# Weights in the slot rows, weighted evictions and whole-chunk additions in a decoder layer with a mixture of experts

## The chip, the cores and the metric

One core of one Trainium2 chip. The metric is the device time of one execution in microseconds (us), median of three runs; the profile comes from an execution of its own.

## The reference, cut to what matters

A decoder layer on 4 x 1024 tokens of width 256, in float32: linear attention, cross attention, and then this feed-forward part. There are 16 experts of inner width 128, two per token, and a shared branch of inner width 704.

```python
shared = silu(x @ shared_w_gate.T) * (x @ shared_w_up.T) @ shared_w_down.T
shared = shared * sigmoid(x @ shared_gate_w.T)
probs = softmax(x @ gate_w.T)
rw, sel = top_k(probs, 2)
rw = rw / rw.sum(axis=-1, keepdims=True)
combine[n, sel] = rw                                  # (tokens, experts)
g, h = split(einsum('nd,edf->nef', x, w_gate_up))
expert_out = einsum('nef,efd,ne->nd', silu(g) * h, w_down, combine)
out = residual + expert_out + shared
```

## The kernel before

Tokens stand in 8 chunks of 4 tiles of 128 tokens; X holds all of them in SBUF, 256 values per tile and partition. After the attention stages the router gives each token two slots; GpSimd scatters the normed rows, each with its output row and the code of its first expert, into `slots_x` in DRAM, while PE works on the shared branch of chunks 1 to 5. Then come 80 slot tiles: load, transpose, expert matmuls, copy out of PSUM by ScalarE, and a scatter of the unweighted outputs to `rows_y`, two rows per token. The shared branch of chunks 6 and 7 comes last. Beside it VectorE does two things in program order: the products and splits that the shared branch's down matmuls wait for (`hid_s`), and the additions of the weighted expert rows to X (`combine`), three tiles after each of the six steps of a chunk. `shared_out(7)` waits for all of those additions, and each chunk's store waits for its own.

Of the kernel before, what the change touches and what calls it, by code (L numbers as in the profile page):

```python
# [9 lines left out]
ALU = mybir.AluOpType  # L10
ACT = mybir.ActivationFunctionType
AX_X = mybir.AxisListType.X

P = 128
B, L, D = 4, 1024, 256
# [3 lines left out]
T = B * L // P  # L19
# [10 lines left out]
NF = len(SF)  # L30
SW = (NF - 1) * P
assert 2 * SF[-1] == P
XW = D + 2
NZ = 12
CB = 6


CS = 3
# [18 lines left out]
def wait(eng, sem, value):  # L57

    if not (isinstance(value, int) and value <= 0):
        eng.wait_ge(sem, value)  # L60


def decoder_layer(nc, x, ctxT, wqT, bq, wkT, bk, wvT, bv, woT, bo, orfT,
# [5 lines left out]
    with ExitStack() as ctx:  # L69
        def sb(name, shape, dt=F32):  # L70
            return ctx.enter_context(nc.sbuf_tensor(name, shape, dt))[tuple(slice(None) for _ in shape)]

        def sem(name):
            return ctx.enter_context(nc.semaphore(name))
# [19 lines left out]
        LNB = sb("LNB", [P, 2])  # L94
        SMX = sb("SMX", [P, 3, TPC])
        LOG = sb("LOG", [P, T, E + 1])
        RW = sb("RW", [P, 2, T])
        SIG = sb("SIG", [P, T])
        SLOT = sb("SLOT", [P, 2, T], I32)
        EID = sb("EID", [P, ST], I32)  # L100
        ECODE = sb("ECODE", [P, ST])
        YROW = sb("YROW", [P, T + 4])
        DESTF = sb("DESTF", [P, 8])
        DEST = sb("DEST", [P, 8], I32)
        SMALL = sb("SMALL", [P, 9, T])
        DESC = sb("DESC", [P, E])
# [119 lines left out]
        GE = ARENA[:, 0:ST * E].rearrange("p (s e) -> p s e", e=E)  # L226

        XE = XN3[:, 0:4 * XW].rearrange("p (b d) -> p b d", b=4)
        XET = XN3[:, 1040:1552].rearrange("p (b d) -> p b d", b=2)
        ESIL = XN3[:, 1552:1808].rearrange("p (b d) -> p b d", b=2)  # L230
        HE = XN3[:, 1808:2064].rearrange("p (b d) -> p b d", b=2)
# [16 lines left out]
        def logit_view(bank):  # L248
# [55 lines left out]
        x_hi_rdy, x_lo_rdy = sem("x_hi_rdy"), sem("x_lo_rdy")  # L304
        h_hi, h_lo = sem("h_hi"), sem("h_lo")
        xe_in = [sem(f"xe_in{k}") for k in range(4)]
        e_t, e_tev, e_w, e_gu, e_silu, e_h, e_dn, e_yev, e_row, e_dest = (
            sem(n) for n in ("e_t", "e_tev", "e_w", "e_gu", "e_silu", "e_h", "e_dn", "e_yev", "e_row", "e_dest"))
        ye_out = [sem(f"ye_out{k}") for k in range(4)]
        yg_in = [sem(f"yg_in{c}") for c in range(CH)]  # L310
        comb1, comb = sem("comb1"), sem("comb")
        stored = sem("stored")
        warm = sem("warm")
        passed = sem("passed")
# [22 lines left out]
        def _(sp):  # L337
# [40 lines left out]
                zero(c + NZ - CH)  # L378
            with sp.Fori(0, CH) as d:
                sp.wait_ge(ln[2][4], TPC * (d + 1))  # L380
                sp.dma_start(XN3T[:, bass.ds(TPC * d, TPC), 0:D], XN3C).then_inc(xn3_save, 16)
                sp.wait_ge(t3_a, 2 * d + 2)
                sp.dma_start(XT[:, :, bass.ds(d * CT, CT)], X3T).then_inc(x3t_save, 16)

# [11 lines left out]
            def load(s, k):  # L396

                wait(sp, e_t, s - 3)
                wait(sp, e_dest, s - 3)
                sp.dma_start(XE[:, k % 4, :], slots_x[bass.ds(s * P, P), :]).then_inc(xe_in[k % 4], 16)  # L400

# [8 lines left out]
            for c in range(CH):  # L410
                sp.dma_start(YG[c], per_token[:, TPC * c:TPC * c + TPC, :, :]).then_inc(yg_in[c], 16)
            for c in range(CH):
                sp.wait_ge(comb, TPC * (c + 1))
                sp.wait_ge(s_res, TPC * (c + 1))
                sp.dma_start(tok(out, c), X[:, TPC * c:TPC * c + TPC, :]).then_inc(stored, 16)
            sp.wait_ge(stored, 16 * CH)
# [3 lines left out]
        def _(pool):  # L420
# [89 lines left out]
            pool.wait_ge(slots_rdy, 1)  # L510
            pool.wait_ge(zeroed, 16 * NZ)
            pool.wait_ge(xn3_save, 16 * CH)
            for t in range(T):
                for j in range(2):
                    pool.indirect_dma_start(slots_x, bass.IndirectOffsetOnAxis(ap=SLOT[:, j, t:t + 1], axis=0),  # L515
                                            XN3T[:, t, :], None).then_inc(sc, 16)

            for s in range(ST):
                pool.wait_ge(e_dest, s + 1)
                pool.wait_ge(e_yev, s + 1)  # L520
                pool.indirect_dma_start(rows_y, bass.IndirectOffsetOnAxis(ap=DEST[:, s % 8:s % 8 + 1], axis=0),  # L521
                                        YE[:, s % 4, :], None).then_inc(ye_out[s % 4], 16)


        @block.scalar
        def _(act):
# [200 lines left out]
            def copy_y(s, k, n):  # L727
                act.wait_ge(e_dn, s + 1)
                wait(act, ye_out[k % 4], 16 * n)
                act.copy(YE[:, k % 4, :], pO[k % 2][:, 0:D]).then_inc(e_yev, 1)  # L730

            for s in range(8):
                copy_xt(s, s)
# [18 lines left out]
        def _(pe):  # L752
# [440 lines left out]
            def tx(s, k, n):  # L1193
                pe.wait_ge(xe_in[k % 4], 16 * (n + 1))
                wait(pe, e_tev, s - 1)
                for h in range(KD):
                    last = pe.transpose(pT[k % 2][:, h * P:h * P + P], XE[:, k % 4, h * P:h * P + P], IDENT[:, :])  # L1197
                last.then_inc(e_t, 1)

            def gu(s, k):  # L1200
# [42 lines left out]
        def _(dve):  # L1243
# [258 lines left out]
            def step(ins):  # L1502

                steps[0] += 1
                ins.then_inc(rt, 1)
                dve.wait_ge(rt, steps[0])
# [41 lines left out]
            def weights():  # L1548

                step(dve.tensor_tensor(SUM, M1, M2, ALU.add))  # L1550
                step(dve.reciprocal(RSUM, SUM))
                step(dve.tensor_tensor(RW[:, 0, :], M1, RSUM, ALU.mult))
                step(dve.tensor_tensor(RW[:, 1, :], M2, RSUM, ALU.mult))
                step(dve.memset(CUM[0][:, 0:16, :], 0.0))
                step(dve.memset(CUM[1][:, 0:16, :], 0.0))
                step(dve.memset(TMP[3][:, 64:128], 0.0))
                step(dve.tensor_copy(XN3T[:, :, D], YROW[:, 0:T]))
                step(dve.tensor_copy(XN3T[:, :, D + 1], PK1))

            tot = CUM[1]  # L1560

# [23 lines left out]
            def slots():  # L1585

                step(dve.tensor_tensor(te(4), tot[:, 15:47, :], pT[0][:, :].rearrange("p (t e) -> p t e", e=E), ALU.add))
                step(dve.tensor_tensor(te(4), te(4), TMP[3][:, None, 144:160].to_broadcast((P, T, E)), ALU.add))
                for j in range(2):
                    step(dve.tensor_tensor(te(0), te(1 + j), te(4), ALU.mult))  # L1590
                    step(dve.tensor_reduce(SMALL[:, 7 + j, :], te(0), AX_X, ALU.add))
                step(dve.tensor_copy(SLOT[:, 0, :], SMALL[:, 7, :]))
                dve.tensor_copy(SLOT[:, 1, :], SMALL[:, 8, :]).then_inc(slots_rdy, 1)  # L1593

            def tile_experts():

                ends = end[0][:, None, 8:24].to_broadcast((P, ST, E))
                step(dve.tensor_tensor(GE, IOTA[:, :, None].to_broadcast((P, ST, E)), ends, ALU.is_ge))
                step(dve.tensor_reduce(TMP[0][:, 0:ST], GE, AX_X, ALU.add))
                step(dve.tensor_scalar(ECODE[:, :], TMP[0][:, 0:ST], float(E - 1), -1.0, ALU.min, ALU.mult))  # L1600
                step(dve.tensor_scalar(ECODE[:, :], ECODE[:, :], float(E), None, ALU.add))

                dve.tensor_scalar(EID[:, :], TMP[0][:, 0:ST], float(E - 1), float(EW), ALU.min, ALU.mult).then_inc(eid_rdy, 1)

# [54 lines left out]
            def dest(s, k, n):  # L1659

                dve.wait_ge(xe_in[k % 4], 16 * (n + 1))
                wait(dve, ye_out[k % 4], 16 * (n - 1))
                dve.scalar_tensor_tensor(DESTF[:, k:k + 1], XE[:, k % 4, D + 1:D + 2], ECODE[:, bass.ds(s, 1)], XE[:, k % 4, D:D + 1],
                                         ALU.is_equal, ALU.add).then_inc(e_row, 1)
                dve.wait_ge(e_row, s + 1)
                dve.tensor_scalar(DEST[:, k:k + 1], DESTF[:, k:k + 1], YROW[:, T + k % 4:T + k % 4 + 1], None, ALU.max).then_inc(e_dest, 1)  # L1666

            dve.wait_ge(ld_exp, 16 * 3)
            dve.wait_ge(sc, 16 * 2 * T)
# [12 lines left out]
            hidden(ST - 1, ST - 1)  # L1682


            def combine(t):
                dve.wait_ge(yg_in[t // TPC], 16)
                for j in range(2):
                    if j:
                        dve.wait_ge(comb1, t + 1)
                    dve.scalar_tensor_tensor(X[:, t, :], YG[t // TPC][:, t % TPC, 1 - j, :], RW[:, j, t:t + 1], X[:, t, :],  # L1690
                                             ALU.mult, ALU.add).then_inc(comb if j else comb1, 1)

            dve.wait_ge(s_res, TPC * CB)
            tiles = 0
            for u in range(CB, CH):
                for f in range(NF):

                    first = tiles
                    pair = max(0, min(T, 3 * (NF * (u - CB) + f) - 3) - tiles)
                    hid_s(u, f, (lambda t=first: combine(t)) if pair else (lambda: None))  # L1700
                    for t in range(first + 1, first + pair):
                        combine(t)
                    tiles += pair
                    if f == 2 and u < CH - 1:
                        split_x(u + 1)
                while u == CH - 1 and tiles < T:
                    combine(tiles)
                    tiles += 1
                dve.wait_ge(comb, tiles)
                shared_out(u)  # L1710


# [36 lines left out]
```

## Time and profile before

| what | value |
|---|---|
| time, median of 3 (range) | 725.94 us (725.75 to 726.66) |
| the profiled execution's own time, its span | 728.25 us, 726.5 us |
| PE busy, whole span | 92% |
| DVE busy, whole span | 58% |
| PE busy, 690 to 727 us | 26.75 of 37 us, granted clock 0.88 |
| DVE busy, 690 to 727 us | 31.68 of 37 us |
| one slot tile's matmuls on the chain of waits, at 664 us | 0.22 + 0.89 + 0.43 = 1.54 us |
| ACT per slot tile: copy in, silu, copy out | 0.377 + 0.278 + 0.373 us |
| DVE product and split of one `hid_s` step | 0.684 + 0.691 us |
| loads of the expert rows issued | 671.45 to 675.4 us |
| first `combine` on DVE | starts at 676.56 us |

The table is read by stage: PE is busy nearly throughout, except in the last 37 us, where DVE is the busier engine. In the chain of waits each line has the start in the span, the length and the work that was waited for.

### The profile page before, as it was taken

The page shows a single profiled execution, that of the slowest core. Times are in us where ns is not written, and L with a number is a line of the kernel's source. Part 1 is how long each engine was busy: PE and PEld are TensorE (multiplying, and loading weights), DVE is VectorE, ACT ScalarE, POOL GpSimd, SP SyncE. Part 2 cuts the span into 40 slices and gives each one's busy share as a digit, 9 for nine tenths or more (in the row PEclk, how much of TensorE's full clock was granted, in tenths as well). Part 3 has the DMA queues.
Part 4 walks back from the last instruction along what each step waited for, and adds up shares of the span by engine and source line. Part 5 has one row for each costly group of instructions (what it writes and reads, how often), then busy time and mean ns, then how long its engine had stood idle before and what let it go on. Part 6 is the DMA issues. An engine that isn't in the chain of part 4 may idle for free.

```text
span 726.5 us, 16412 instructions
## 1 busy us (share of the span) xinstructions
PE 669.6 (92%) x5918; PEld 527.0 (73%) x5919; DVE 420.3 (58%) x1084; ACT 295.2 (41%) x625; POOL 245.2 (34%) x261
## 2 busy tenths in 40 slices
PE   4899999986799999997979999999999999999994
PEld 2688888872457677775666555788888888888884
DVE  3555555424567667784422875454455655654898
ACT  1144444445456555541232411224345555555321
POOL 3011233100104422344123007777425665665000
PEclk9999999997799999998989999999999999999997
DMA  7952111100001011110011007822225554553952
GB/s 259 327 238 92 58 48 48 48 4 1 1 0 58 14 49 59 59 59 28 31 59 58 1 0 245 307 103 102 89 67 160 160 160 151 166 162 109 403 190 102
DMA packets 43855, 77.61 MB, mean 107 GB/s; under 512 B 7648, under 2 KB 32032, under 8 KB 42784
## 3 DMA queue, kind: packets, MB, share of 16 engines
q1 hardware_dynamic: 35920, 57.69, 23.0%
q0 software_dynamic: 6912, 18.95, 7.3%
q8 instruction: 31, 0.51, 0.3%
q10 hardware_dynamic: 976, 0.33, 0.2%
q14 instruction: 16, 0.13, 0.1%
HBM read 34.86 MB, written 33.70 MB: 94 GB/s over the span
## 4 chain that ended last, share of the span: by engine, by line
PE 84%; DVE 7%; POOL 2%; issue 2%; ACT 2%; DMA 1%; DVEq 0%; SPq 0%; POOLq 0%; ACTq 0%
PE pO L754 26%; PE pK L754 22%; PE pF L754 19%; PE pT L754 10%; PE pT L1197 3%; PE pT L942 2%; POOL ARENA L488 2%; DVE X L1690 2%; PE pT L774 1%; ACT ARENA L590 1%; DMA ARENA<-in_xwvT 1%; DVE ln_st L1248 1%; DVE ARENA L1365 1%; DVE ARENA L1362 1%; DVE ARENA L1371 1%
## 5 line engine op out<-in xcount | busy, mean ns | idle before, releaser
L521 POOL DMA_INDIRECT rows_y<-XN,DEST x80 | 80.7, 1009 | 71.2 <-DVE DEST L1666 65.0
L437 POOL TENSOR_SCALAR ln_ve<-ln_mv 128x4 f32<-128x4 f32 x24 | 5.6, 231 | 258.1 <-DVE ln_mv L1252 257.0
L754 PE MATMUL pK<-XN 128*128 128x128 f32 x640 | 85.2, 276 | 1.5 <-DVE XN L1652 1.5
L515 POOL DMA_INDIRECT slots_x<-XN,SLOT x64 | 64.5, 1007 | 63.5 <-DVE SLOT L1593 44.3
L754 PE MATMUL pO<-SPLIT 128*128 128x256 f32 (+2 forms) x456 | 74.4, 311 | 5.6 <-DVE SPLIT L1497 3.9
L754 PEld LDWEIGHTS pK<-XN 128*128 128x128 f32 x640 | 77.8, 192 | 2.1 <-DVE XN L1652 1.7
L754 PE MATMUL pT<-SPLIT 128*128 128x256 f32 (+1 forms) x480 | 75.6, 311 | 0.0
L754 PEld LDWEIGHTS pT<-SPLIT 128*128 128x128 f32 x480 | 66.1, 194 | 11.0 <-issue 6.1
L754 PEld LDWEIGHTS pO<-SPLIT 128*128 128x128 f32 (+1 forms) x456 | 64.7, 192 | 12.7 <-DVE SPLIT L1497 4.5
L658 ACT ACTIVATE WQO<-pK 128x512 f32<-128x512 f32 (+1 forms) x48 | 28.4, 595 | 62.4 <-PE pK L754 62.3
L754 PE MATMUL pO<-ARENA,XN 128*128 x160 | 47.9, 381 | 0.3 <-DVE XN L1657 0.3
L1657 DVE TENSOR_TENSOR XN<-XN,pK 128x128 f32<-128x128 f32 x80 | 23.1, 288 | 41.8 <-ACT XN L725 36.8
L754 PE MATMUL pK<-SPLIT 128*128 128x512 f32 x180 | 47.2, 397 | 0.0
L699 ACT CAST SPLIT<-WQO 128x512 fp32r<-128x512 f32 (+1 forms) x30 | 18.6, 621 | 64.4 <-DVE WQO L1493 64.4
L488 POOL TENSOR_SCALAR ARENA<-X,ln_mv,ln_rstd 128x256 f32<-128x256 f32 x32 | 39.4, 1243 | 1.9 <-POOL ln_rstd L439 1.9
L1652 DVE COPY XN<-ARENA 128x512 f32 x80 | 33.8, 422 | 8.5 <-issue 8.5
L754 PE MATMUL pF<-SPLIT 128*128 128x512 f32 x150 | 38.2, 390 | 0.0
L1248 DVE BATCH_NORM_STATS2 ln_st<-X 128x6 f32<-128x256 f32 (+1 forms) x96 | 33.7, 413 | 7.1 <-DMA X<-in_x 4.6
L725 ACT ACTIVATE XN<-pK 128x128 f32<-128x128 f32 x80 | 22.2, 278 | 37.9 <-PE pK L754 37.9
L754 PEld LDWEIGHTS pK<-SPLIT 128*128 128x128 f32 x180 | 32.3, 189 | 6.5 <-issue 0.3
L1197 PE MATMUL pT<-IDENT,XN 128*128 128x128 f32 x160 | 30.9, 276 | 5.3 <-issue 5.3
L730 ACT COPY XN<-pO 128x256 f32<-128x256 f32 x80 | 29.8, 373 | 14.6 <-PE pO L754 14.6
(222 smaller groups left out, 1385.3 us busy)
## 6 DMA issues: line engine op xcount, KB each, us to landing
slots_x<-ARENA SPq DMA_DIRECT2D x12, 860.0 KB, 5.7
XN<-slots_x SPq DMA_DIRECT2D x80, 129.0 KB, 2.1
X<-in_x SPq DMA_DIRECT2D x8, 512.0 KB, 5.7
XN<-ARENA SPq DMA_DIRECT2D x8, 512.0 KB, 3.3
XT<-ARENA SPq DMA_DIRECT2D x8, 512.0 KB, 3.1
ARENA<-in_wgu SPq DMA_DIRECT2D x2, 2048.0 KB, 16.4
XN<-rows_y SPq DMA_DIRECT2D x4, 1024.0 KB, 8.3
ARENA<-rows_y SPq DMA_DIRECT2D x4, 1024.0 KB, 16.8
```

Of the source, the lines that this page charges most:

```text
L488: pool.tensor_scalar(XN3C[:, j, :], X[:, bass.ds(TPC * e + j, 1), :].rearrange("p j d -> p (j d)"), mv[:, j, 0:1], rs[:, j:j + 1], ALU.sub ...
L515: pool.indirect_dma_start(slots_x, bass.IndirectOffsetOnAxis(ap=SLOT[:, j, t:t + 1], axis=0), XN3T[:, t, :], None).then_inc(sc, 16)
L521: pool.indirect_dma_start(rows_y, bass.IndirectOffsetOnAxis(ap=DEST[:, s % 8:s % 8 + 1], axis=0), YE[:, s % 4, :], None).then_inc(ye_out[s ...
L658: act.activation(SIL[f % 2][P - SF[f]:P, :], pK[f % 2][0:SF[f], :], ACT.Silu).then_inc(silu_rdy, 1)
L699: act.copy(r32(HTH[f % 3][0:SF[f], :]), SIL[f % 2][0:SF[f], :]).then_inc(h_hi, 1)
L725: act.activation(ESIL[:, k % 2, :], pK[k % 2][:, 0:FF], ACT.Silu).then_inc(e_silu, 1)
L730: act.copy(YE[:, k % 4, :], pO[k % 2][:, 0:D]).then_inc(e_yev, 1)
L754: return pe.matmul(out_, lhsT, rhs, start=start, stop=stop, **kw)
L1197: last = pe.transpose(pT[k % 2][:, h * P:h * P + P], XE[:, k % 4, h * P:h * P + P], IDENT[:, :])
L1248: dve.bn_stats(st[:, j, :], X[:, TPC * c + j, :]).then_inc(ln[n][0], 1)
L1652: dve.tensor_copy(WE[:, k % 2, :], ARENA[:, bass.ds(w, KD * 2 * FF)]).then_inc(e_w, 1)
L1657: dve.tensor_tensor(HE[:, k % 2, :], ESIL[:, k % 2, :], pK[k % 2][:, FF:2 * FF], ALU.mult).then_inc(e_h, 1)
```

## The change

The two routing weights go into columns of the row that is scattered: a row has 260 values, with (output row, weight) ahead of the 256 features for the first choice and behind them for the second, and each scatter writes the 258 values that belong to its choice. ScalarE scales each expert output by its slot's weight as it copies it out of PSUM. `combine` then has no weights: DVE adds a whole chunk (128 x 1024) at a time, twice for chunks 0 to 4 and once for chunks 5 to 7, whose two rows GpSimd adds to each other first. The additions are given to the steps of chunks 6 and 7 by the list `share`.

```diff
-XW = D + 2
-NZ = 12
+XW = D + 4
+NZ = 13
+CP = 3
...
+            pairs_x = slots_x.rearrange("r (q a) -> (r q) a", a=2)
...
-                    pool.indirect_dma_start(slots_x, bass.IndirectOffsetOnAxis(ap=SLOT[:, j, t:t + 1], axis=0),
-                                            XN3T[:, t, :], None).then_inc(sc, 16)
+                    pool.indirect_dma_start(pairs_x, bass.IndirectOffsetOnAxis(ap=SLOT[:, j, t:t + 1], axis=0),
+                                            XN3T[:, t, 2 * j:2 * j + D + 2], None).then_inc(sc, 16)
...
+            for c in range(CH - CP, CH):
+                pool.wait_ge(yg_in[c], 16)
+                pool.tensor_tensor(YG[c][:, :, 0, :], YG[c][:, :, 0, :], YG[c][:, :, 1, :], ALU.add).then_inc(y_sum, 1)
...
-                act.copy(YE[:, k % 4, :], pO[k % 2][:, 0:D]).then_inc(e_yev, 1)
+                act.wait_ge(e_wgt, s + 1)
+                act.activation(YE[:, k % 4, :], pO[k % 2][:, 0:D], ACT.Copy, scale=WGT[:, k % 8:k % 8 + 1]).then_inc(e_yev, 1)
...
-                dve.scalar_tensor_tensor(DESTF[:, k:k + 1], XE[:, k % 4, D + 1:D + 2], ECODE[:, bass.ds(s, 1)], XE[:, k % 4, D:D + 1],
-                                         ALU.is_equal, ALU.add).then_inc(e_row, 1)
-                dve.wait_ge(e_row, s + 1)
-                dve.tensor_scalar(DEST[:, k:k + 1], DESTF[:, k:k + 1], YROW[:, T + k % 4:T + k % 4 + 1], None, ALU.max).then_inc(e_dest, 1)
+                head, tail = XE[:, k % 4, 0:2], XE[:, k % 4, D + 2:XW]
+                dve.tensor_tensor(WGT[:, k:k + 1], head[:, 1:2], tail[:, 1:2], ALU.add).then_inc(e_wgt, 1)
+                dve.scalar_tensor_tensor(DEST[:, k:k + 1], head[:, 0:1], tail[:, 0:1], YROW[:, T + k % 4:T + k % 4 + 1],
+                                         ALU.add, ALU.max).then_inc(e_dest, 1)
...
-            def combine(t):
-                dve.wait_ge(yg_in[t // TPC], 16)
-                for j in range(2):
-                    if j:
-                        dve.wait_ge(comb1, t + 1)
-                    dve.scalar_tensor_tensor(X[:, t, :], YG[t // TPC][:, t % TPC, 1 - j, :], RW[:, j, t:t + 1], X[:, t, :],
-                                             ALU.mult, ALU.add).then_inc(comb if j else comb1, 1)
+            def combine(c, w):
+                dve.wait_ge(yg_in[c], 16)
+                xc = X[:, TPC * c:TPC * c + TPC, :]
+                if c >= CH - CP:
+                    dve.wait_ge(y_sum, c - (CH - CP) + 1)
+                if w:
+                    dve.wait_ge(comb1, c + 1)
+                dve.tensor_tensor(xc, xc, YG[c][:, :, w, :], ALU.add).then_inc(comb1 if w == 0 and c < CH - CP else comb, 1)
...
+            sums = [(c, w) for c in range(CH) for w in range(2 if c < CH - CP else 1)]
+            share = (0, 0, 1, 1, 1, 1, 2, 1, 2, 1, 2, 1)
...
-                    pair = max(0, min(T, 3 * (NF * (u - CB) + f) - 3) - tiles)
-                    hid_s(u, f, (lambda t=first: combine(t)) if pair else (lambda: None))
-                    for t in range(first + 1, first + pair):
-                        combine(t)
+                    n = share[NF * (u - CB) + f]
+                    hid_s(u, f, (lambda i=done: combine(*sums[i])) if n else (lambda: None))
+                    for i in range(done + 1, done + n):
+                        combine(*sums[i])
```

## Rows read from the trace of the kernel before

**Rows 1.** Chain of waits, 655 to 727 us: start, length, what (us).

```profile
691.11 3.05 PE pO L754 x24
...
701.98 0.41 DVE X L1690
...
722.60 0.78 DVE X L1471 x2
```

**Rows 2.** Chain of waits, 400 to 727 us: shared branch of chunk 5.

```profile
509.09 3.05 PE pO L754 x24
...
529.01 4.55 PE pO L754 x36
```

**Rows 3.** Groups by shape: operation xcount | busy us, mean ns | idle before.

```profile
L448 POOL TENSOR_TENSOR X<-X,BOR 128x1024 f32 x6 | 14.3, 2376 | 0.0
...
L1690 DVE SCALAR_TENSOR_TENSOR X<-ARENA,RW,X 128x256 f32<-128x256 f32 x32 | 14.8, 482 | 0.6
...
L1481 DVE TENSOR_TENSOR SPLIT<-XT,SPLIT 128x1024 fp32r<-128x1024 f32 x5 | 6.1, 1224 | 0.0
```

More of the change, by code:

```diff
@@ L96, in decoder_layer @@
         LOG = sb("LOG", [P, T, E + 1])
-        RW = sb("RW", [P, 2, T])
         SIG = sb("SIG", [P, T])
@@ L100, in decoder_layer @@
         EID = sb("EID", [P, ST], I32)
-        ECODE = sb("ECODE", [P, ST])
         YROW = sb("YROW", [P, T + 4])
-        DESTF = sb("DESTF", [P, 8])
+        WGT = sb("WGT", [P, 8])
         DEST = sb("DEST", [P, 8], I32)
@@ L228, in decoder_layer @@
         XE = XN3[:, 0:4 * XW].rearrange("p (b d) -> p b d", b=4)
+        assert 4 * XW == 1040
         XET = XN3[:, 1040:1552].rearrange("p (b d) -> p b d", b=2)
@@ L306, in decoder_layer @@
         xe_in = [sem(f"xe_in{k}") for k in range(4)]
-        e_t, e_tev, e_w, e_gu, e_silu, e_h, e_dn, e_yev, e_row, e_dest = (
-            sem(n) for n in ("e_t", "e_tev", "e_w", "e_gu", "e_silu", "e_h", "e_dn", "e_yev", "e_row", "e_dest"))
+        e_t, e_tev, e_w, e_gu, e_silu, e_h, e_dn, e_yev, e_wgt, e_dest = (
+            sem(n) for n in ("e_t", "e_tev", "e_w", "e_gu", "e_silu", "e_h", "e_dn", "e_yev", "e_wgt", "e_dest"))
         ye_out = [sem(f"ye_out{k}") for k in range(4)]
         yg_in = [sem(f"yg_in{c}") for c in range(CH)]
-        comb1, comb = sem("comb1"), sem("comb")
+        y_sum, comb1, comb = sem("y_sum"), sem("comb1"), sem("comb")
         stored = sem("stored")
@@ L380, in _ @@
                 sp.wait_ge(ln[2][4], TPC * (d + 1))
-                sp.dma_start(XN3T[:, bass.ds(TPC * d, TPC), 0:D], XN3C).then_inc(xn3_save, 16)
+                sp.dma_start(XN3T[:, bass.ds(TPC * d, TPC), 2:2 + D], XN3C).then_inc(xn3_save, 16)
                 sp.wait_ge(t3_a, 2 * d + 2)
@@ L398, in load @@
                 wait(sp, e_t, s - 3)
+                wait(sp, e_wgt, s - 3)
                 wait(sp, e_dest, s - 3)
@@ L412, in _ @@
             for c in range(CH):
-                sp.wait_ge(comb, TPC * (c + 1))
+                sp.wait_ge(comb, c + 1)
                 sp.wait_ge(s_res, TPC * (c + 1))
@@ L1196, in tx @@
                 for h in range(KD):
-                    last = pe.transpose(pT[k % 2][:, h * P:h * P + P], XE[:, k % 4, h * P:h * P + P], IDENT[:, :])
+                    last = pe.transpose(pT[k % 2][:, h * P:h * P + P], XE[:, k % 4, 2 + h * P:2 + h * P + P], IDENT[:, :])
                 last.then_inc(e_t, 1)
@@ L1551, in weights @@
                 step(dve.reciprocal(RSUM, SUM))
-                step(dve.tensor_tensor(RW[:, 0, :], M1, RSUM, ALU.mult))
-                step(dve.tensor_tensor(RW[:, 1, :], M2, RSUM, ALU.mult))
+                step(dve.tensor_tensor(XN3T[:, :, 1], M1, RSUM, ALU.mult))
+                step(dve.tensor_tensor(XN3T[:, :, D + 3], M2, RSUM, ALU.mult))
                 step(dve.memset(CUM[0][:, 0:16, :], 0.0))
@@ L1556, in weights @@
                 step(dve.memset(TMP[3][:, 64:128], 0.0))
-                step(dve.tensor_copy(XN3T[:, :, D], YROW[:, 0:T]))
-                step(dve.tensor_copy(XN3T[:, :, D + 1], PK1))
+                step(dve.tensor_copy(XN3T[:, :, 0], YROW[:, 0:T]))
+                step(dve.tensor_scalar(XN3T[:, :, D + 2], YROW[:, 0:T], 1.0, None, ALU.add))
             tot = CUM[1]
@@ L1591, in slots @@
                     step(dve.tensor_reduce(SMALL[:, 7 + j, :], te(0), AX_X, ALU.add))
-                step(dve.tensor_copy(SLOT[:, 0, :], SMALL[:, 7, :]))
-                dve.tensor_copy(SLOT[:, 1, :], SMALL[:, 8, :]).then_inc(slots_rdy, 1)
+                step(dve.tensor_scalar(SLOT[:, 0, :], SMALL[:, 7, :], float(XW // 2), None, ALU.mult))
+                dve.tensor_scalar(SLOT[:, 1, :], SMALL[:, 8, :], float(XW // 2), 1.0, ALU.mult, ALU.add).then_inc(slots_rdy, 1)
             def tile_experts():
@@ L1599, in tile_experts @@
                 step(dve.tensor_reduce(TMP[0][:, 0:ST], GE, AX_X, ALU.add))
-                step(dve.tensor_scalar(ECODE[:, :], TMP[0][:, 0:ST], float(E - 1), -1.0, ALU.min, ALU.mult))
-                step(dve.tensor_scalar(ECODE[:, :], ECODE[:, :], float(E), None, ALU.add))
                 dve.tensor_scalar(EID[:, :], TMP[0][:, 0:ST], float(E - 1), float(EW), ALU.min, ALU.mult).then_inc(eid_rdy, 1)
@@ L1682, in _ @@
             hidden(ST - 1, ST - 1)
-            def combine(t):
-                dve.wait_ge(yg_in[t // TPC], 16)
-                for j in range(2):
-                    if j:
-                        dve.wait_ge(comb1, t + 1)
-                    dve.scalar_tensor_tensor(X[:, t, :], YG[t // TPC][:, t % TPC, 1 - j, :], RW[:, j, t:t + 1], X[:, t, :],
-                                             ALU.mult, ALU.add).then_inc(comb if j else comb1, 1)
+            def combine(c, w):
[8 more added lines that the diff above has]
+            share = (0, 0, 1, 1, 1, 1, 2, 1, 2, 1, 2, 1)
+            assert sum(share) == len(sums)
             dve.wait_ge(s_res, TPC * CB)
-            tiles = 0
+            done = 0
             for u in range(CB, CH):
                 for f in range(NF):
-                    first = tiles
-                    pair = max(0, min(T, 3 * (NF * (u - CB) + f) - 3) - tiles)
-                    hid_s(u, f, (lambda t=first: combine(t)) if pair else (lambda: None))
-                    for t in range(first + 1, first + pair):
-                        combine(t)
-                    tiles += pair
+                    n = share[NF * (u - CB) + f]
+                    hid_s(u, f, (lambda i=done: combine(*sums[i])) if n else (lambda: None))
+                    for i in range(done + 1, done + n):
+                        combine(*sums[i])
+                    done += n
                     if f == 2 and u < CH - 1:
                         split_x(u + 1)
[L1706 to L1709, printed above, removed]
+                if u == CH - 1:
+                    dve.wait_ge(comb, CH)
                 shared_out(u)
```

## The prediction, made before the changed kernel was timed

> What bounds the kernel changes hands near its end. Until 701 us the chain of waits runs on PE; from there to the end it runs on DVE, through `combine` and the `hid_s` steps queued behind it [rows 1]. PE, which needs chunk 7's hidden products from DVE, idles some 10 us of the last 37.
>
> The change removes 64 additions of 0.482 us from DVE, 30.8 us, and puts in 13 of 128 x 1024, which I price as the split of that shape, 1.224 us: 15.9 us [rows 3]. GpSimd's three additions cost about 2.4 us each, from about 690 us, and are wanted only at about 709 us, so they hide. A step of chunk 7 then costs DVE at most 1.375 + 2 x 1.224 = 3.8 us, against about 4.2 us of matmuls: DVE falls off the path and PE sets the end.
>
> The sum: without waits PE repeats chunk 5, where the last down matmuls ended 529.01 + 4.55 - 509.09 = 24.5 us after the start of the x24 block [rows 2]. From 691.11 that gives 715.6 us [rows 1]. In the last step one addition stands between product and split, which I estimate delays the last down matmul by 0.5 us: 716.1. `shared_out` adds 1.7 to 1.9 us, so DVE ends at 718.0 instead of 723.4 [rows 1]; the store behind it is unchanged. The gain is about 5.4 us, to 720.5 us.
>
> The slot tiles should not change. DVE still has two tiny operations per tile, and ScalarE has 1.03 us of work in a PE period of 1.54 us, so even a slower weighted copy has room. The scatter has as many rows of as many bytes as before.
>
> The strongest way to a slower kernel is that weighting out of PSUM stretches the slot loop: 0.1 us in each of 80 tiles would give back 8 us, to 728.5 us.
>
> I predict 720.5 us, range 718.8 to 722.8, with chances of 0.93 for faster by over 0.2%, 0.04 for within 0.2% and 0.03 for slower.

## The result, and the profile after

In the rows PE is TensorE, DVE is VectorE, ACT is ScalarE and POOL is GpSimd.

| | before | after |
|---|---|---|
| median (range) of 8 runs each | 727.27 us (725.75 to 728.57) | 724.01 us (721.91 to 724.94) |
| the profiled execution's own time, its span | 728.25, 726.5 us | 723.40, 721.6 us |
| DVE busy, whole span | 420.3 us | 396.9 us |
| PE busy, whole span | 669.6 us | 667.4 us |

The ratio of the times is 0.9951, 95% interval 0.9935 to 0.9967: the kernel became faster by 3.6 us, between 2.4 and 4.7 (the two medians themselves differ by 3.3). The forecast had been 5.4 us, a ratio of 0.9925, which lies outside this interval, and the time of 724.01 us lies above the forecast's range, which ended at 722.8. More runs of the kernel before had also moved its own median up from 725.94 us.

The chain of waits of the changed kernel has these pieces (start, length, what; us), to be read beside [rows 1]:

```profile
690.44 3.06 PE pO L763 x24
...
701.45 0.72 DVE X L1699
...
715.09 1.71 PE pO L763 x12
...
717.76 0.78 DVE X L1480 x2
```

The end of VectorE's work moved from 723.4 to 718.5 us, but the chain still runs through VectorE in chunk 7, which the forecast had expected to be off it. Chunk 5, from which the forecast took the length of an undisturbed chunk [rows 2], repeats to 0.1 us (528.08 + 4.55 - 508.17 = 24.46 us):

```profile
508.17 3.05 PE pO L763 x24
...
528.08 4.55 PE pO L763 x36
```

By line, the additions (duration min/median/max in ns, first and last start) and, below, in the groups by shape of 660 to 727 us, GpSimd's three:

```profile
L1699 DVE TENSOR_TENSOR X<-X,XN x8: 1209/1217/1226, 675.9 to 703.7; 128x1024 f32<-128x1024 f32 x8
L1699 DVE TENSOR_TENSOR X<-X,ARENA x5: 1208/1210/1227, 705.4 to 713.2; 128x1024 f32<-128x1024 f32 x5
```

```profile
L530 POOL TENSOR_TENSOR ARENA<-ARENA 128x1024 f32<-128x1024 f32 x3 | 7.4, 2482 | 22.4 <-DMA ARENA<-rows_y 22.3
```

The prices of [rows 3] hold: 1.21 us for a whole-chunk addition (1.224 was used), 2.4 us and a little for one on GpSimd. So no operation was mispriced. What is odd stands in the timeline of VectorE and of GpSimd at the start of chunk 7:

```profile
695.69 1.22 DVE L1699 TENSOR_TENSOR X<-X,XN 128x1024 f32<-128x1024 f32 x1
696.83 2.89 DVE L1506 TENSOR_TENSOR SPLIT<-WQO,SPLIT 128x512 fp32r<-128x512 f32 x1
699.64 1.21 DVE L1699 TENSOR_TENSOR X<-X,XN 128x1024 f32<-128x1024 f32 x1
...
702.51 0.68 DVE L1506 TENSOR_TENSOR SPLIT<-WQO,SPLIT 128x512 fp32r<-128x512 f32 x1
```

```profile
689.67 4.86 POOL L530 TENSOR_TENSOR ARENA<-ARENA 128x1024 f32<-128x1024 f32 x2 [20.30 <-DMA ARENA<-rows_y]
696.50 2.66 POOL L530 TENSOR_TENSOR ARENA<-ARENA 128x1024 f32<-128x1024 f32 x1 [1.97 <-DMA ARENA<-rows_y]
```

The first split of chunk 7 takes 2.89 us where its kind takes 0.68. GpSimd's third addition ends at 696.50 + 2.66 = 699.16 us, and the split ends 0.56 us later, at 699.72. The GpSimd addition is itself 0.27 us longer than the shortest of its kind (2.387): it was issued at 696.50, while VectorE's addition of 695.69 was still running. The timeline of PE shows what follows; the brackets are its waits:

```profile
690.28 3.21 PE L763 MATMUL pO<-SPLIT 128*128 128x256 f32 x24
...
699.77 1.70 PE L763 MATMUL pO<-SPLIT 128*128 128x256 f32 x12 [0.60 <-DVE SPLIT L1506]
...
715.09 1.69 PE L763 MATMUL pO<-SPLIT 64*128 64x256 f32 x12 [0.70 <-DVE SPLIT L1506]
```

In the kernel before, the last two blocks of down matmuls had waited longer:

```profile
713.88 1.70 PE L754 MATMUL pO<-SPLIT 128*128 128x256 f32 x12 [1.44 <-DVE SPLIT L1497]
718.07 2.61 PE L754 MATMUL pO<-SPLIT 64*128 64x256 f32 x12 [2.49 <-DVE SPLIT L1497]
```

The very last block took 2.61 us there and 1.69 in the changed kernel. The granted clock was 0.58 from 718 to 721 us, near the lower of its two levels (1.2 GHz), after these two waits; around the same block of the changed kernel (715 to 717 us) it was 1.00. This is not where the gain comes from: the slow block ended at 720.68 us, and the last `shared_out` waited longer still, for VectorE's additions, which ended at 721.68:

```profile
717.94 3.74 DVE L1690 SCALAR_TENSOR_TENSOR X<-ARENA,RW,X 128x256 f32<-128x256 f32 x8
721.72 1.66 DVE L1471 SCALAR_TENSOR_TENSOR X<-pO,SIG,X 128x256 f32<-128x256 f32 x4
```

The long split gives theory A: one GpSimd addition locks a two-input operation of VectorE out for 2.2 us, VectorE's queue starts chunk 7 late, and the delay is still there at the end. Theory B: the long split is a single event of one execution, and VectorE's queue holds PE back by its own work. Rival C: the gain comes from GpSimd's help, so that additions taken from it make the kernel slower.

### The profile page after: what moved, and what is told of

Same layout as the page of the kernel before. It is cut to its first block, busy times and chain, and to the rows that moved or that the text cites. A ratio compares the mean times of both kernels' runs of the same rounds, so it can differ in the third digit from the quotient of the medians.

```text
span 721.6 us, 16320 instructions
## 1 busy us (share of the span) xinstructions
PE 667.4 (92%) x5918; PEld 525.0 (73%) x5919; DVE 396.9 (55%) x1031; ACT 302.7 (42%) x625; POOL 249.6 (35%) x264
## 4 chain that ended last, share of the span: by engine, by line
PE 84%; DVE 7%; issue 3%; POOL 3%; ACT 2%; DMA 1%; DVEq 0%; SPq 0%; POOLq 0%; ACTq 0%
PE pO L763 26%; PE pK L763 22%; PE pF L763 19%; PE pT L763 10%; PE pT L1206 3%; PE pT L951 2%; POOL ARENA L491 2%; PE pT L783 1%; DVE X L1699 1%; DMA ARENA<-in_xwvT 1%; DVE ln_st L1257 1%; ACT ARENA L598 1%; DVE ARENA L1374 1%; DVE ARENA L1371 1%; DVE ARENA L1380 1%
## 5 line engine op out<-in xcount | busy, mean ns | idle before, releaser
L525 POOL DMA_INDIRECT rows_y<-XN,DEST x80 | 77.7, 971 | 74.5 <-DVE DEST L1672 61.3
L739 ACT ACTIVATE XN<-pO,WGT 128x256 f32<-128x256 f32 x80 | 38.0, 475 | 16.1 <-PE pO L763 16.1
```

The lines of the kernel that those rows point to most:

```text
L739: act.activation(YE[:, k % 4, :], pO[k % 2][:, 0:D], ACT.Copy, scale=WGT[:, k % 8:k % 8 + 1]).then_inc(e_yev, 1)
```

## The experiments

All four ran on one chip, beside 15 runs of the kernel before (median 727.51 us); the ratio in the row of the first profile is against the 8 runs of the result (median 727.27 us). To compare single profiles, a tail is used: from the start of the block of 24 down matmuls (x24) that ends chunk 6, in the timeline of PE, to the end of the span. The kernel before has one profile, so how much its tail varies is not known; the changed kernel's two tails are equal to 0.02 us.

| kernel | x24 block starts | span | tail | median time | ratio to before (95%) |
|---|---|---|---|---|---|
| before | 690.94 | 726.5 | 35.6 us | 727.51 | |
| changed, first profile | 690.28 | 721.6 | 31.3 us | 724.01 | 0.9951 (0.9935 to 0.9967) |
| changed, again | 689.66 | 721.0 | 31.3 us | 723.71 | 0.9947 (0.9934 to 0.9961) |
| GpSimd's additions left out | 690.25 | 720.3 | 30.0 us | 722.46 | 0.9928 (0.9915 to 0.9942) |
| all 16 additions on VectorE | 690.38 | 720.4 | 30.0 us | 722.19 | 0.9933 (0.9919 to 0.9947) |
| weights alone, additions per tile | 689.55 | 722.9 | 33.3 us | 725.88 | 0.9980 (0.9971 to 0.9989) |

### The changed kernel again

No edit.

> The changed kernel once more, as the yardstick for the three others on this chip. Theory A (GpSimd's additions lock VectorE's two-input operations out): the third GpSimd addition, which starts about when its load lands near 696 us, again stands beside one VectorE operation drawn out to 1.5 to 3 us instead of 0.68. Theory B (the drawn-out split of 2.89 us was a single event of one execution, and VectorE's queue by itself holds TensorE back): no such operation, and the same stalls of TensorE in chunk 7. Both: ratio to the kernel before 0.9935 to 0.9967.

Measured 723.71 us. The timelines of VectorE and of GpSimd have the event again:

```profile
695.08 1.22 DVE L1699 TENSOR_TENSOR X<-X,XN 128x1024 f32<-128x1024 f32 x1
696.22 2.89 DVE L1506 TENSOR_TENSOR SPLIT<-WQO,SPLIT 128x512 fp32r<-128x512 f32 x1
```

```profile
688.57 4.92 POOL L530 TENSOR_TENSOR ARENA<-ARENA 128x1024 f32<-128x1024 f32 x2 [19.81 <-DMA ARENA<-rows_y]
695.39 3.16 POOL L530 TENSOR_TENSOR ARENA<-ARENA 128x1024 f32<-128x1024 f32 x1 [1.89 <-DMA ARENA<-rows_y]
```

GpSimd's third addition started 0.31 us after VectorE's addition; in the first profile it was 0.81 us. It took 3.16 us instead of 2.66, and the split still 2.89. If 2.39 us of it was work, that work began 0.14 us before the end of VectorE's addition in both profiles (at 696.16 and 696.77 us): GpSimd had waited for VectorE, and then VectorE's split for GpSimd. 695.39 + 3.16 = 698.55 us, and the split ends at 699.11, again 0.56 us later. So it is no single event. GpSimd's first addition, too, started here beside a split of VectorE, and was 0.2 us longer than the second, which took 2.38:

```profile
688.22 0.68 DVE L1506 TENSOR_TENSOR SPLIT<-WQO,SPLIT 64x512 fp32r<-64x512 f32 x1
```

```profile
688.57 2.58 POOL L530 TENSOR_TENSOR ARENA<-ARENA 128x1024 f32<-128x1024 f32 x1 [19.81 <-DMA ARENA<-rows_y]
```

### GpSimd's three additions left out

Chunks 5 to 7 then get only one of their two expert rows.

```diff
-            for c in range(CH - CP, CH):
-                pool.wait_ge(yg_in[c], 16)
-                pool.tensor_tensor(YG[c][:, :, 0, :], YG[c][:, :, 0, :], YG[c][:, :, 1, :], ALU.add).then_inc(y_sum, 1)
...
-                if c >= CH - CP:
-                    dve.wait_ge(y_sum, c - (CH - CP) + 1)
```

> The changed kernel without GpSimd's three additions; VectorE's 13 additions stand where they stood, so chunks 5 to 7 get one of their two expert rows only (that part of the sum is left out). Theory A: no VectorE operation in chunk 7 is drawn out, the down matmuls wait less, and the kernel is 1.2 to 1.9 us faster than the changed one, near 0.9930 of the kernel before. The Trainium skill, SBUF — State Buffer, says of a VectorE operation with two SBUF inputs beside a GpSimd operation that reads SBUF that the one that starts second blocks until the first has ended; that would be this outcome. Theory B: within 0.3 us of the changed kernel, as VectorE's own work in chunk 7 is unchanged.

Measured 722.46 us, 1.25 us under the changed kernel on the same chip, and a tail 1.3 us shorter. The intervals of the two ratios overlap, so the times alone would be weak evidence; the tails and the operations in them carry it. The timeline of VectorE has the same operations in the same order, the first split at its usual length:

```profile
695.66 1.22 DVE L1694 TENSOR_TENSOR X<-X,XN 128x1024 f32<-128x1024 f32 x1
696.80 0.68 DVE L1503 TENSOR_TENSOR SPLIT<-WQO,SPLIT 128x512 fp32r<-128x512 f32 x1
697.40 1.22 DVE L1694 TENSOR_TENSOR X<-X,XN 128x1024 f32<-128x1024 f32 x1
...
707.54 0.69 DVE L1499 TENSOR_TENSOR WQO<-WQO,pF 128x512 f32<-128x512 f32 x1 [0.78 <-PE pF L760]
```

At 707.54 us VectorE waits for PE: it has caught up. In the timeline of PE the first down matmul of chunk 7 (698.98) waits for nothing: the split it needs ended at 697.48, 1.5 us earlier. One wait is left:

```profile
690.25 3.21 PE L760 MATMUL pO<-SPLIT 128*128 128x256 f32 x24
...
698.98 1.59 PE L760 MATMUL pO<-SPLIT 128*128 128x256 f32 x12
...
713.73 1.69 PE L760 MATMUL pO<-SPLIT 64*128 64x256 f32 x12 [0.54 <-DVE SPLIT L1503]
```

Theory B falls: the long split came in both profiles with GpSimd's additions and not without them, while VectorE's own work is unchanged.

### All 16 additions on VectorE

The edit above, and one more addition in each of the steps 4, 5 and 6 of chunk 6:

```diff
-CP = 3
+CP = 0
...
-            share = (0, 0, 1, 1, 1, 1, 2, 1, 2, 1, 2, 1)
+            share = (0, 0, 1, 2, 2, 2, 2, 1, 2, 1, 2, 1)
```

> The whole result, without GpSimd: VectorE does 16 additions, and the three more stand in the last three steps of chunk 6, so that chunk 7 has the same additions per step as in the changed kernel. Theory A: three additions of 1.22 us fit into VectorE's idle time of chunk 6 (1.8, 1.1 and 4.0 us ahead of three of its operations in the trace), nothing locks, so 1.2 to 1.9 us faster than the changed kernel. Rival C (GpSimd's help is what the change gains by, VectorE's total decides): about 3 us slower than the changed kernel, as VectorE does 3.7 us more.

Measured 722.19 us, 1.5 us under the changed kernel. VectorE does three additions more and the tail is as short as without them; it still waits for PE ahead of `shared_out` of chunk 6 and again in the fifth step of chunk 7:

```profile
693.63 1.66 DVE L1477 SCALAR_TENSOR_TENSOR X<-pO,SIG,X 128x256 f32<-128x256 f32 x4 [2.78 <-PE pO L760]
...
707.68 0.69 DVE L1499 TENSOR_TENSOR WQO<-WQO,pF 128x512 f32<-128x512 f32 x1 [0.78 <-PE pF L760]
```

Rival C falls: taking the additions from GpSimd did not make the kernel slower, and the tail lost the same 1.3 us as without them.

### The weights alone, additions per tile

GpSimd's additions are left out here too, with VectorE doing all of them. `combine` is called as in the kernel before, three tiles a step, and differs from it in one statement. Against the kernel before:

```diff
-                    dve.scalar_tensor_tensor(X[:, t, :], YG[t // TPC][:, t % TPC, 1 - j, :], RW[:, j, t:t + 1], X[:, t, :],
-                                             ALU.mult, ALU.add).then_inc(comb if j else comb1, 1)
+                    dve.tensor_tensor(X[:, t, :], X[:, t, :], YG[t // TPC][:, t % TPC, 1 - j, :], ALU.add).then_inc(comb if j else comb1, 1)
```

> The weights travel in the slot rows and ScalarE applies them, as in the changed kernel, but the additions stay per tile, 64 of 128 x 256, three tiles a step, all on VectorE, as in the kernel before. If the load of VectorE's queue in the last 30 us sets the end: an addition costs 0.42 us (the split of that shape took 0.419) instead of 0.482, some 40 of them are in that queue, so about 2.4 us faster than the kernel before, ratio 0.996 to 0.998, and 1 to 2 us slower than the changed kernel. If the weighted eviction (0.475 us against 0.373) costs time in the slot loop, this kernel shows it as a period over 1.54 us per tile, and it would be no faster than before.

Measured 725.88 us, 1.6 us under the kernel before, with a tail 2.2 us shorter; 2.2 us above the changed kernel. By line, an unweighted addition costs 0.424 us:

```profile
L1694 DVE TENSOR_TENSOR X<-X,XN x32: 407/424/427, 675.2 to 699.1; 128x256 f32<-128x256 f32 x32
L1694 DVE TENSOR_TENSOR X<-X,ARENA x32: 409/424/430, 700.1 to 717.7; 128x256 f32<-128x256 f32 x32
```

PE's last down matmul still waits 2.12 us for VectorE, against 2.49 in the kernel before and 0.70 in the changed one. And as in the kernel before, eight additions stand behind the last split:

```profile
714.26 0.68 DVE L1503 TENSOR_TENSOR SPLIT<-WQO,SPLIT 64x512 fp32r<-64x512 f32 x1
714.86 3.25 DVE L1694 TENSOR_TENSOR X<-X,ARENA 128x256 f32<-128x256 f32 x8
```

So 2.2 us of the tail come from taking the weight out of the addition. From this kernel to the one with all 16 whole-chunk additions on VectorE the tail falls by a further 3.3 us (33.35 to 30.02). That step changes two things, the size of the additions and where they stand: `share` leaves none behind the last split. No run separates the two.

## Why the prediction was wrong in size

The kernel became 3.6 us faster (ratio 0.9951, 0.9935 to 0.9967), where 5.4 us had been forecast, and took 724.01 us, above a forecast range that ended at 722.8. The main cause of the shortfall is that GpSimd's additions were counted as free: one of them held up VectorE in the last stage, which cost 1.3 us (this hold-up is called the lock below).

**The main cause of the gain was read rightly: VectorE's queue behind the last 30 us.** In the kernel before, the additions of the weighted expert rows stood in VectorE's program between the products and splits that PE's down matmuls wait for, and the last addition ended just ahead of the last `shared_out` (the sum with the shared branch). The change took VectorE's additions from 64 of 0.484 us (31 us) to 13 of 1.21 us (15.8 us). The tail, from the start of the last block of matmuls of chunk 6 to the end, fell from 35.6 to 31.3 us, by 4.2 us. With the weights applied by ScalarE but 64 additions of 0.424 us kept, all on VectorE, it fell by 2.2 us. With 16 whole-chunk additions, all on VectorE, it fell by 3.3 us more, by their size and by their places together (none stands behind the last split any more); no run separates these two. GpSimd's share then took 1.3 us back.

**The step that failed: "GpSimd's three additions hide".** They were priced rightly, at about 2.4 us each, and the last of them ended 10 us before VectorE wanted the first of their sums. But they were judged by their results alone, and not by what they do to VectorE while they run. The third one ran beside the first steps of chunk 7, and there a split of 0.68 us took 2.89 us, in both profiles of the changed kernel, ending 0.56 us after GpSimd's addition. Without GpSimd's additions that split was done 1.5 us before PE needed it; held for 2.2 us it came too late, and PE's first down matmul of chunk 7 waited 0.60 us. VectorE's later steps could not make up for it, and every later block of PE started 1.1 to 1.3 us later than without the lock; the last down matmul waited 0.70 us instead of 0.54. With GpSimd's three additions left out (chunks 5 to 7 then get one of their two expert rows) and nothing else changed, the kernel took 722.46 us instead of 723.71, the split took 0.68 us and the tail was 30.0 us; with those additions given to VectorE in chunk 6, where it waits for PE anyway, it took 722.19 us and the tail was 30.0 us again. The tail of the kernel before was 35.56 us, so without the lock it falls by 5.5 us, the size that was forecast. By the tails, which agree to 0.03 us within each pair of profiles, the lock cost 1.3 us; by the median times it was 1.25 and 1.5 us, with intervals that overlap.

The Trainium skill, SBUF — State Buffer, section "Who interferes with whom", has this as a rule: a VectorE instruction with two SBUF inputs contends with a GpSimd instruction that reads SBUF, and the one that comes second waits for the whole of the first. The trace agrees in both directions: the split was held to the end of GpSimd's addition, and GpSimd's addition grew from 2.39 to 3.16 us where it started 0.3 us after one of VectorE's. The split reads both its inputs from SBUF, as does the addition.

**"VectorE falls off the path and PE sets the end" failed with it in the changed kernel.** After the lock VectorE waited for PE no more until the last `shared_out`, and the chain of waits ran on through VectorE. Where nothing locked the step held up to the fifth step of chunk 7: VectorE waited 0.78 us for PE there. The forecast had put 0.5 us on the last down matmul for the addition that stands between the last product and the last split; it waited 0.54 us in the kernels without GpSimd's additions. There the end of VectorE's work came 26.8 us after chunk 6's last block began in the chain of waits (690.41 to 717.19), where 26.9 had been forecast; in the changed kernel it was 28.1 us.

**"The slot tiles should not change" held.** ScalarE's weighted copy took 0.475 us instead of 0.373, and the period per tile stayed at 1.54 us, as PE's matmuls set it.

**The base was low.** The forecast time of 720.5 us was counted from a median of 725.94 us of three runs; eight gave 727.27. That alone moves the forecast time to 727.27 - 5.4 = 721.9 us, which the range held. The lock's 1.3 us on top makes 723.2, outside the range. The remaining 0.8 us to the measured 724.01 are not explained.

**Open.** In each of the five comparisons the median time fell by less than the tail did, by 0.2 to 1.0 us (changed kernel again: 3.8 against 4.2; all additions on VectorE: 5.3 against 5.5). That is within the intervals of the ratios, 0.7 to 1.2 us to either side, and all five tails are set against the one profile of the kernel before. Common to all four changed kernels are the wider slot rows, the thirteenth zeroing store, the weighted copy and VectorE's new small operations in the slot tiles. None was tried by itself. Also open is how much of the gain comes from larger additions and how much from their places.

## What to carry to other kernels

Work given to an engine off the critical path has to be checked twice: for when its result is wanted, and for what else it takes while it runs. Look in the timeline for which operations of the critical engine will stand beside it. Here 3.7 us of VectorE work, put into VectorE's own idle time one chunk earlier, cost nothing that the tail shows, while the same additions on GpSimd cost 1.3 us. An operation much longer than others of its group can hide a wait that no list of idle time shows: compare its end with what ended on the other engine just before.

## What the runs showed of the hardware

- A GpSimd addition with both inputs in SBUF held a VectorE split with two SBUF inputs for about 2.2 us (2.89 us instead of 0.68), and was held itself by a VectorE addition (2.66 and 3.16 us, 2.39 undisturbed) and by a split (2.58). The trace counts this as busy time.
- VectorE's `shared_out` operations, one input from PSUM and one from SBUF, showed no delay beside GpSimd: the four of chunk 6, of which the first 1.0 us lay beside GpSimd's second addition (693.52 to 694.53 us), took 1.66 us, and as long with GpSimd's additions left out.
- In the kernel before, TensorE's last block of matmuls came after waits of 1.44 and 2.49 us, ran at a granted clock of 0.58 and took 2.61 us. In the changed kernel it came after a wait of 0.70 us, at a granted clock of 1.00, and took 1.69 us; with the weights moved but the additions per tile it came after a wait of 2.12 us, at 0.99, and took 1.69 us too.
- One addition of 128 x 1024 took 1.21 us, four of 128 x 256 took 4 x 0.424 = 1.70 us by their durations; the weighted form took 0.484 us per 128 x 256. ScalarE's copy of 128 x 256 out of PSUM took 0.373 us plain and 0.475 us with a weight per partition.
